# A graph layer's first pass: segments run after the keys instead of between the steps

### What does this kernel compute?

```python
xn = _layernorm(x, axis=-1)
agg = jax.ops.segment_sum(xn[src], dst, num_segments=6250)     # the graph convolution's sum over edges
...
qkv = (xn @ w_qkv).reshape(B, N, 3, H, D)                      # w_qkv is 512 x 1536, eight heads of 64
q = jax.nn.softmax(q, axis=-1)
k = jax.nn.softmax(jax.nn.elu(k) + 1.0, axis=-2)
context = jnp.einsum('bhnd,bhde->bhne', q, jnp.einsum('bhnd,bhne->bhde', k, v))
...
```

### Which lines change?

PE's list takes the queries of a tile, the turn of the next tile and the keys of this one, and then all segments of the tile. VectorE's list takes the tile's keys and queries first, unpacks the tile after next (`unpair`), and then does all additions. Tile buffers, banks, semaphores, the ring, and the lists of the other engines are the same.

```diff
@@ PE
             for n in range(FIRST, TILES):
                 per = share(n - FIRST, REST, KQ_SEGS)
-                turn_xn(n)
-                segment(w)
-                segment(w + 1)
+                if n == FIRST:
+                    turn_xn(n)
                 queries(n)
-                segment(w + 2)
+                if n + 1 < TILES:
+                    turn_xn(n + 1)
                 keys(n)
-                for k in range(3, per):
+                for k in range(per):
                     segment(w + k)
                 w += per
@@ VectorE
                 at = tiles_of(w, per)
-                add(w, at[0])
-                add(w + 1, at[1])
+                if n == FIRST:
+                    unpair(1)
                 keys_queries(n)
-                unpair(n + 1 - FIRST)
-                for k in range(2, per):
+                if n + 2 - FIRST <= REST:
+                    unpair(n + 2 - FIRST)
+                for k in range(per):
                     add(w + k, at[k])
                 w += per
```

### What did one profiled run look like?

How to read it: one execution, slowest core, us unless ns; L and a number is a source line. 1 busy time by engine, 2 the same in 40 slices (tenths; PEclk the granted TensorE clock), 3 DMA queues, 4 the chain that set the end, 5 groups by cost and what they waited for, 6 DMA issues and landing times.

```text
span 2387.6 us, 37239 instructions
## 1 busy us (share of the span) xinstructions
PE 2206.0 (92%) x10448; PEld 1349.1 (57%) x10449; DVE 1381.6 (58%) x2613; ACT 590.6 (25%) x1414; POOL 1397.9 (59%) x1360
## 2 busy tenths in 40 slices
PE   0299999999999999999989999999499989999998
PEld 0044444444444444444467777777377766776776
DVE  6656666666777776666645555554644445554554
ACT  3722222222111111111222222222122223332332
POOL 2767777777777777777742222220278735554554
PEclk9999999999999999999999999999699999999999
DMA  8688888888888878888754444444377577665664
GB/s 307 229 288 268 266 264 269 253 263 251 259 273 270 283 249 287 267 257 267 228 160 137 124 144 136 130 133 157 95 251 269 212 238 242 217 188 166 198 193 140
DMA packets 235053, 526.90 MB, mean 221 GB/s; under 512 B 45398, under 2 KB 54102, under 8 KB 234672
## 3 DMA queue, kind: packets, MB, share of 16 engines
q0 software_dynamic: 96416, 282.22, 38.5%
q1 hardware_dynamic: 138512, 243.14, 30.1%
HBM read 409.20 MB, written 149.76 MB: 234 GB/s over the span
## 4 chain that ended last, share of the span: by engine, by line
PE 85%; DMA 4%; DVE 4%; POOL 3%; issue 3%; ACT 1%; DVEq 0%; SPq 0%; POOLq 0%; ACTq 0%
PE bank L1023 58%; PE bank L1102 15%; PE bank L1017 6%; PE bank L1144 6%; POOL work L724 2%; DMA edge_node<-base_rows,work 2%; DMA arena<-in_x_dram 1%; ACT work L824 1%; POOL work L705 0%; ACT arena L831 0%; DVE work L1366 0%; DMA arena<-in_L_ffn_b_fq_dram 0%; DMA work<-xn_pair,edge_src 0%; DMA work<-in_L_ffn_br_fq_dram 0%; DMA xn_pair<-work 0%
## 5 line engine op out<-in xcount | busy, mean ns | idle before, releaser
L724 POOL DMA_INDIRECT work<-xn_pair,edge_src x882 | 929.4, 1054 | 286.7 <-issue 244.1
L1023 PE MATMUL bank<-arena,work 128*128 128x512 f32 (+1 forms) x2016 | 924.3, 597 | 24.0 <-ACT work L824 24.0
L1023 PEld LDWEIGHTS bank<-arena,work 128*128 128x128 f32 x2016 | 367.8, 191 | 392.8 <-issue 338.3
L1023 PE MATMUL bank<-work 128*128 128x128 f32 (+1 forms) x3164 | 456.8, 296 | 18.1 <-DVE work L1820 9.3
L1023 PEld LDWEIGHTS bank<-work 128*128 128x128 f32 x3164 | 401.9, 195 | 123.3 <-issue 119.0
L1403 DVE TENSOR_TENSOR arena<-bank,arena 128x512 f32 x392 | 270.3, 690 | 309.0 <-PE bank L1102 295.8
L1102 PE MATMUL bank<-work 128*128 128x512 f16 x1764 | 437.7, 379 | 11.8 <-issue 10.1
L824 ACT ACTIVATE work<-bank 128x512 f32<-128x512 f32 x410 | 239.5, 597 | 534.4 <-PE bank L1017 524.1
L1102 PEld LDWEIGHTS bank<-work 128*128 128x128 f16 x1764 | 171.5, 100 | 254.6 <-issue 127.4
L1017 PE MATMUL bank<-ident,work 128*128 128x128 f32 x1436 | 217.8, 275 | 32.7 <-DVE work L1764 17.1
L1017 PEld LDWEIGHTS bank<-ident,work 128*128 128x128 f32 x1436 | 176.1, 143 | 89.0 <-issue 51.5
(11 more groups left out here) (170 smaller groups left out, 1559.6 us busy)
## 6 DMA issues: line engine op xcount, KB each, us to landing
slot_x<-work SPq DMA_DIRECT2D x56, 515.0 KB, 5.1
work<-slot_x SPq DMA_DIRECT2D x112, 257.5 KB
work<-xn_pair SPq DMA_DIRECT2D x95, 256.0 KB, 4.9
work<-xn_pair,edge_src POOLq DMA_INDIRECT x882, 4.6
q_rows<-work SPq DMA_DIRECT2D x49, 256.0 KB, 3.8
k_rows<-work SPq DMA_DIRECT2D x49, 256.0 KB, 3.6
work<-k_rows SPq DMA_DIRECT2D x49, 256.0 KB, 4.1
work<-q_rows SPq DMA_DIRECT2D x49, 256.0 KB, 4.4
```

Source lines behind the costliest of these rows:

```text
L724: pool.indirect_dma_start(out=to, out_offset=None, in_=xn_pair[:, :], in_offset=bass.IndirectOffsetOnAxis(ap=index, axis=0), bounds_check= ...
L1023: last = pe.matmul(to, s, m, start=c == 0, stop=c == len(stationary) - 1)
```

### What were the times without the change?

| | before |
|---|---|
| median of three runs | 2383.25 us |
| the profiled execution | 2389.36 us, span 2387.6 us |
| PE busy over the span | 2206.0 us (92%) |
| granted TensorE clock over the span | 0.985 |
| 400 to 450 us: PE, VectorE, ScalarE, GpSimd busy | 50.00, 31.86, 12.29, 38.59 us |
| the same 50 us: granted clock, share of the DMA engines | 1.00, 0.83 |
| PE's waits between 140 and 660 us, all of them | 2.1, 1.2, 0.9 and 0.3 us |

### Faster or slower?

The kernel needs nearly the same time, 0.26% more.

The changed kernel takes 2389.71 us (median of 18 runs, 2382.43 to 2394.0) against 2383.8 us (18 runs, 2374.74 to 2390.56). The ratio is 1.0026, interval 1.0016 to 1.0037: about 6 us slower. The two profiled executions hide this, since that of the kernel before took 2389.36 us, 5.6 above its median, and that of the changed kernel 2388.97. So the traces are compared stretch by stretch.

What follows compares the result with a forecast made beforehand. PE was taken as the bound, without gaps: 46 tiles with 186 segments, 10.76 us per four-segment tile, make about 497 us, the whole pass, unchanged. So no measurable change: 2382 us, range 2376 to 2389.

Steps and rivals of the forecast that it cites:

- The steady tile: PE inside the pass: a four-segment tile takes 10.76 us without gaps; no matmul added or removed, type changes cost nothing visible.
- a late GpSimd: Gather ring: slots free in bursts; losing 0.3 us per tile with PE waiting gives 2397 us; chance of any slowdown 0.07.
- the reserve of two tiles: Gather ring: a burst frees four segments, each needed only two tiles later, so PE stays without waits.
- The spare time in a tile: GpSimd in the pass: about 10.3 us of gathers per 10.76 us tile.
- The copy before the queries: ScalarE's copy of the turned tile, before the next queries: about 2 us after the keys, against 3.44 us of segments.
- The 2 us of gain allowed for: PE's tiles: four vanished float32/float16 changes in each of 46, if each gave back 0.01 us; chance of faster 0.06.

Runs made afterwards that it cites:

- a kernel whose stream is only some 2 us late: Changed kernel with segments back in their old places, only the turn still moved: 1.0007, 2383.33 us; with six gathers left out 0.9991, 2381.49 us.

### Why was the prediction wrong?

**The main cause.** The change made the kernel about 6 us slower (ratio 1.0026) because the segments, moved behind the keys, free the slots of the gather ring later in each tile. GpSimd, whose gathers fetch the segments' rows into this ring, slips against PE, by 8.75 us at the start of the pass and still 7.92 at its end, where PE itself is 2.58 behind. At the end of the pass segments stand without products between them, PE empties the ring, and it waits 5.6 us for gathers where it waited 2.1. Behind the longest of these waits PE's granted clock is at 0.50 from 642 to 645 us, which costs 1.5 us more. The first product of the second pass starts at 650.35 us instead of 643.76. These runs show it. With the segments behind the keys in only the last four of 46 tiles the kernel is at 1.0025. With the same PE cycle, but each tile's segments ahead of its queries, it is at 0.9988. And a kernel with the late placement in the first 23 tiles goes from 1.0039 to 0.9991 when six gathers are left out in mid-pass, which leaves PE's order of work as it is. The same six left out of a kernel whose stream is only some 2 us late are worth a third of that (1.0007 to 0.9991).

**The steady tile: right.** The prediction summed a tile to 10.76 us and found nothing to win between float32 and float16 work. After the change a tile takes 10.76 us (401.70 to 412.46), and a turn with a product behind it 0.44 (408.59 to 409.02 is 0.43). Fewer changes between the types gave nothing.

**GpSimd: the step that failed.** The prediction named a late GpSimd as the strongest way to slower and set it aside: "a burst frees four segments, about 10.3 us of gathers per 10.76 us tile, and each is needed only two tiles later, so I expect PE to stay without waits". That holds in the middle of the pass and not at its end. There the last tile's five segments and the next nine come with no float32 product of a tile between, a slot is needed again within one tile's time, and the reserve of two tiles is gone. In place of no waits the runs showed 5.6 us of waits for gathers before the second pass. The rows from 300 to 600 us could not show this; the timeline from 630 to 645 us could, where the kernel before already waits 2.10 us before a segment whose gather landed only at 642.70.

**The spare time in a tile.** The prediction counted 10.3 us of gathers in a tile of 10.76 us. By that some 0.4 us are to spare, and a delay of 8 us would be made up in about twenty tiles. In the changed kernel this could hardly help, as the slots come free late in every tile: up to 370 us the closest gather of a tile starts 0.5 us behind the segment that freed its slot, and from 400 us on 1.8, so that the stream could be some 1.3 us earlier and no more. But the delay isn't made up where the slots allow it either. In the kernel with the late placement in its first 23 tiles only, the gathers stay as late through the other 23, though slots are free 7.8 us and more before they are used. Once or twice in a tile a gather starts under a VectorE operation with two inputs in SBUF and ends 0.87 us after it; by the rows, the 0.33 us lost are what the stream would have gained.

**The copy before the queries: right inside, missed at the start.** The prediction set 2 us of ScalarE against 3.44 us of segments. The pass's first tile has no segments ahead of its queries now: 1.56 us of waiting. With 0.50 at the last keys and 0.29 before the turn of the maxima, PE's own waits make up 2.3 of the 6.6 us at the start of the second pass. That they count for less than the gathers is seen where six gathers are left out: the kernel with the late placement in its first half, which has the 1.56 us, and the one with the segments in their old place, which has not, are then both at 0.9991.

**The size.** 2382 us was forecast, 2376 to 2389, and 2389.71 measured. The 2 us of gain allowed for were not there, and the price put on a late GpSimd, 2397 us, was for a wait in every tile. It came at the pass's end alone.

### What carries over to other kernels?

When work is moved within a loop, look at who is fed by it and how far ahead that one runs, and then at the places where the loop ends: a ring that is deep enough in the steady state is emptied where its consumer runs without the work that paced it. A producer at 97% of the pace needs many rounds to make up a single delay, and if it shares anything with another engine on the same cycle it may never do so. Two cheap tests separate these: apply the change to the last few iterations only, and leave out a little of the producer's work in the middle.

### What did the runs show of the hardware?

A gather's issue on GpSimd takes 1.00 us alone, and longer if it starts while VectorE still has more than some 0.13 us to go in an operation with two SBUF inputs: it then ends 0.87 us behind that operation. In the changed kernel from 400 to 520 us each of the long gathers, 1.33 to 1.36 us, ends 0.87 to 0.88 us behind line 1417. One of them in the timeline of that kernel:

```profile
236.29 0.68 DVE L1417 TENSOR_TENSOR work<-work 128x512 f32<-128x512 f32 x1
236.50 1.33 POOL L724 DMA_INDIRECT work<-xn_pair,edge_src  x1 [0.30 <-issue]
```

VectorE ends at 236.97, the gather at 237.83. Where 0.09 us or less of such an operation was left (line 1391, 18 times between 400 and 600 us), the gather took its 1.00 us, and so did two that started within 0.02 us of the operation's own start. Additions with one input in PSUM (line 1403) ran over the start of some 36 short gathers in the same stretch and lengthened none. The Trainium skill, SBUF — State Buffer, section "Who interferes with whom", states that a VectorE instruction with two SBUF inputs contends with a GpSimd instruction that reads SBUF; these rows agree. No kernel was run in which such an operation is taken away, so its part in keeping the stream late rests on the rows.

The surprise is the fixed cadence: 24 gathers took 32.3 us, three PE tiles, whether the ring's slots set the pace (the kernel before, up to 370 us) or, with slots free long before, the meeting with VectorE's operation (the late placement in the first half only).

PE's clock falls behind a wait of this kind. Windows of the changed kernel (busy time of PE, PEld, VectorE, ScalarE, GpSimd, then the granted clock, DMA share, GB/s):

```profile
641.00:645.00 4.00, 3.07 (x11) 2.19 (x12) 2.48 (x6) 0.00 (x0) 3.09 (x4) 0.62 0.94 342
645.00:650.00 5.00, 3.76 (x18) 1.56 (x17) 3.79 (x8) 0.63 (x1) 4.06 (x4) 0.96 0.83 276
```

The granted clock was 1.00 up to 641 us, PE had stood idle for 4.33 us, and from 642 to 645 us it was 0.50. There the segment and line 1129 ran at the lower level, 1.2 GHz, and took 1.66 and 1.71 us for 0.86 and 1.00. That added 1.5 us to the wait. The Trainium skill, TensorE: Matmul & The Clock Gate, section "HAM oscillation — how this bites in real kernels", describes waits for data that put PE back to the lower clock; this row agrees. The same windows show the DMA engines at 0.94 busy. The late gathers share them with the first four loads of the second pass (256 KB each, issued from 638.07 us). The gather that ended the wait of 4.33 us was issued at 634.44 us and took 7.40 us to land; in the kernel before the same gather was issued at 626.51 us and took 4.91, ahead of the loads there. So of the 10.42 us by which it landed later, 7.93 are its late issue and 2.49 its slower landing. That the loads slow the landing is likely by these times and was not tried by a run.
